# Two attention stages on one core: float32 q and k in slots of 16 columns, scores and maxima from row-tile products, and another last stage

## The chip, the core and the metric

The program runs on one core of a Trainium2 chip. The core has a matrix engine (PE, with its weight loads PEld), a vector engine (DVE), an activation engine (ACT), GpSimd (POOL), SyncE (SP), which issues most DMAs, and 16 DMA engines. PE writes to PSUM, eight banks of 512 float32 in each of 128 partitions. The metric is the device time of one execution in microseconds; less is better.

## What is computed

A two-layer network of attention and a mixture of experts, on x of 32 x 256 x 128. Each layer has an adaptive layer norm, attention with 16 heads of 8, a residual, a second norm and experts. Cut to the attentions, which the change is about:

```python
# first layer
q = rms_norm(split_heads(x @ w_q.T)); k = rms_norm(split_heads(x @ w_k.T)); v = split_heads(x @ w_v.T)
scores = jnp.einsum('bhqd,bhkd->bhqk', q, k) / jnp.sqrt(jnp.float32(dk))
scores = jnp.tanh(scores / SOFTCAP) * SOFTCAP                 # 50
probs = jax.nn.softmax(jnp.where(causal[None, None], scores, -jnp.inf), axis=-1)
y = jnp.einsum('bhqk,bhkd->bhqd', probs, v) ... @ w_o.T
# second layer: no norm of q and k, no tanh, so the softmax needs its row maxima
q, k, v = jnp.split(x @ w_attn, 3, axis=-1)
att = jnp.einsum('bhqd,bhkd->bhqk', q, k) * (1.0 / math.sqrt(HD))
att = jax.nn.softmax(jnp.where(causal[None, None], att, -jnp.inf), axis=-1)
```

The experts' results of the second layer are scaled by their gates, added, scaled by gb and added to x: the last stage.

## The kernel before

The program is a sequence: set-up; the first attention, a loop over 32 batches; routing; the first experts (71 tiles of 256 rows); the second attention, again 32 batches; routing; the second experts; the last stage. Engines run their own instruction lists and meet at semaphores.

A loop step b holds work of several batches: `stage(n, work)` is the work of batch b+n. The order in each engine's `step` is written by hand and is the order of its list: no engine passes a waiting instruction.

A batch has six chunks of scores: halves of eight heads, each with two chunks of four heads by 256 queries for the first 128 keys and one of eight heads by 128 queries for the other keys. A chunk fills two PSUM banks (1024 columns).

In the first attention `front_slots` (DVE) normalizes q and k and splits each float32 number into f16 high and low parts, in slots of 32 columns a head. `transposed_qk` (PE, L856) makes 16 transposes, `front_copies` (DVE, L1268 and L1272) copies the result to QT and KT, and `scores` (PE, L911) multiplies f16 with all 128 rows, alternating banks 0-1 and 2-3. ACT does tanh and exp (L678, L680), POOL the causal mask (L470), PE `values` in four 32-column tiles (L930, L932). The results go back through `transposed_o`, `back_values`, `transposed_y`, `projection` and `back_residual` (attn, L1341). `transposed_o(0)` waits for the logits of an earlier batch, which DVE copies behind `step_roots`, the chain of reciprocal square roots.

In the second attention `split` (DVE) makes three bf16 pieces of q and k, `fill_q` and `fill_k` (ACT) place them in slots of 64 columns, `maxima` (DVE, L1295 and L1297) reduces twelve banks of products (banks 4 and 5 in turn), `fill_maxima` splits the negated maxima into three pieces too, `transposed_qm` transposes q again with them, and `scores` then gives scores less their maxima.

In the last stage SP loads each batch's two expert rows and its gate row (L398, L399; four buffers), ACT scales (L795), DVE adds and multiplies (L1535 to L1538), ACT stores.

Of the kernel before, what the change touches and what calls it, by code (L numbers as in the profile page):

```python
# [15 lines left out]
P = 128  # L16
TB = S // P
NT = NB * TB
# [10 lines left out]
SLOT = (32, 64)  # L29
# [74 lines left out]
def adaln_kernel(nc, x, c_t, wmod, wqkv, wo, router, gate_b, exp0, exp1, out):  # L104
# [5 lines left out]
    with ExitStack() as ctx:  # L110
# [6 lines left out]
        def dram(name, shape, dt=f32):  # L117
# [18 lines left out]
        causal = sb("causal", [P, P], bf16)  # L136
        ps = ctx.enter_context(nc.psum_tensor("ps", [P, 8, 512], f32))
# [14 lines left out]
        pieces = sb("pieces", [P, 3, 512], bf16)  # L152
        ms = sb("ms", [P, 64])
        Qx = sb("Qx", [P, 2 * H * 64], bf16)
        Kx = sb("Kx", [P, 2 * H * 64], bf16)
        QT = [sb(f"QT{i}", [P, 8 * S], bf16) for i in range(2)]
        QTa = sb("QTa", [P, 8 * S], bf16)
        KT = [sb(f"KT{i}", [P, 2 * 8 * S], bf16) for i in range(2)]
# [13 lines left out]
        mxr = sb("mxr", [P, 3, 2 * H])  # L172


        iota_i = sb("iota_i", [P, 2 * NT + HI + NJ + 3 * E], i32)
# [19 lines left out]

        we = [probs_all[:, i * 1536:i * 1536 + max(W_E)] for i in range(4)]
# [3 lines left out]
              [KT[0][:, :].bitcast(f32)[:, i * 2 * D:(i + 1) * 2 * D].rearrange("p (s c) -> p s c", s=2) for i in range(8)]]  # L200
# [6 lines left out]
        yfin = [yin[0][:, :, :, :], yin[1][:, :, :, :]] + [QT[i][:, 0:8 * D].bitcast(f32).rearrange("p (k t c) -> p k t c", k=2, t=2)  # L207
                                                           for i in range(2)]
        gfin = [modG[0][:, :], modG[1][:, :], modF[0][:, 0:D], modF[1][:, 0:D]]
# [3 lines left out]

        final_dve = sem("final_dve")
        final_scaled = sem("final_scaled")
        final_used, final_in, stored = sem("final_used"), [sem(f"final_in{i}") for i in range(4)], sem("stored")
# [5 lines left out]
        for l in range(2):  # L222
            names = {}
            own = (("qk_psum", "tanh_done", "hidden_ready"),
                   ("pieces_dve", "slots_act", "tq_psum", "tk_psum", "qa_ready", "k_ready", "max_psum", "max_done", "m_ready",
                    "up_act", "z_ready", "mid_psum", "s_ready"))[l]
            for name in own + ("roots_dve", "front_dve", "front_pool", "xn_ready", "h_ready", "hT_psum", "hT_ready", "qkv_psum",
                               "qkv_ready", "slots_ready", "qk_ready", "v_ready", "score_psum", "exp_done", "masked",
# [14 lines left out]
        L[1]["combined"] = sem("combined")  # L243
        L[1]["y_in"] = [sem(f"y_in{i}") for i in range(2)]

        ROOTS = (22, 21)
        FRONT = (9, 7)
        PIECES = 4
        BACK = 2
        QK_STEPS = (5, 2)  # L250
        Q_SLOTS = ((0, 0, 3), (1, 3 * HD, 2), (2, 5 * HD, 1))
# [36 lines left out]
        def fours(eng, step):  # L288

            for p in range(4):  # L290
                step(Tile(0, p))
            with eng.Fori(1, NB // 4) as i:
                for p in range(4):
                    step(Tile(i, p))

# [8 lines left out]
        def heads(l):  # L304
            return P // SLOT[l]

        def chunk_blocks(c):

            half, kind = c // 3, c % 3
            if kind < 2:  # L310
                return [(i * S, S, half * 8 + kind * 4 + i, 0, 0) for i in range(4)]
            return [(i * P, P, half * 8 + i, 1, P) for i in range(8)]


        @block.sync
        def _(sp):
            sp.dma_start(wqkv_sb[:, :, :], wqkv.rearrange("l p n -> p l n")).then_inc(setup_dma, 16)
# [3 lines left out]
            sp.dma_start(probs[0][:, 0:1536].rearrange("p (l n) -> p l n", l=2),  # L321
                         wmod.rearrange("l p n -> p l n")).then_inc(setup_dma, 16)
            sp.dma_start(tanh[0][:, 0:2 * NB].rearrange("p (l n) -> p l n", l=2),
                         c_t.rearrange("l p n -> p l n")).then_inc(setup_dma, 16)

            sp.wait_ge(setup_dve, 12)
            for l in range(2):
# [1255 lines left out]
```

## Time and profile before

| | us |
|---|---|
| median of 3 runs (lowest, highest) | 2510.16 (2509.14, 2512.47) |
| the profiled execution | 2506.62 |
| its span | 2504.9 |
| busy: PE, DVE, ACT, POOL | 1790.9, 1676.5, 1297.1, 1265.7 |
| mean granted PE clock | 0.876 of 2.4 GHz |

The page divides the span into 40 slices of 62.6 us, and each digit is a busy share in tenths:

```profile
PE   3666676667447999847777877788777259999960
DVE  6988888889792221137888888888888773333325
DMA  1110111110004666620110110111100015665657
```

The slices show the sequence: first attention to slice 10 (DVE 8), routing, the first experts with DMA at 6, the second attention from slice 17 to 31 (DVE 8 again), routing, the second experts (PE 9), and the last stage in the last slice and a half. Busy time is no bound by itself: what matters is which wait ends last in a stage.

### The profile page before, as it was taken

The numbers are of one execution on the slowest core, as the hardware profiler recorded it, in microseconds if no ns is written. First come the engines' busy times: TensorE is split into PE (matmuls) and PEld (weight loads), VectorE is DVE, ScalarE is ACT, GpSimd is POOL, SyncE is SP. The second block draws the span as 40 slices with busy tenths as digits, with TensorE's granted clock in tenths as the row PEclk, the third lists the DMA queues.
The fourth block names the chain that finished last, engine by engine and source line by source line (L and its number), as shares of the span: only waits on it lengthen the run. The fifth ranks groups of instructions, "written<-read, shape, count | busy, mean of one in ns | idle before, by whom it ended". The sixth has DMA issues, their size and how long they took to land.

```text
span 2504.9 us, 53313 instructions
## 1 busy us (share of the span) xinstructions
PE 1790.9 (71%) x15866; PEld 1357.3 (54%) x15868; DVE 1676.5 (67%) x4715; ACT 1297.1 (52%) x2219; POOL 1265.7 (51%) x1620
## 2 busy tenths in 40 slices
PE   3666676667447999847777877788777259999960
PEld 1444454445325888825555555555555138888750
DVE  6988888889792221137888888888888773333325
ACT  2877787778352222215656556565565153333325
POOL 3444444544305444355665665656653116777750
PEclk7888888888658999979999899998999659999985
DMA  1110111110004666620110110111100015665657
GB/s 49 32 29 28 34 32 28 28 32 23 15 0 142 185 188 186 175 55 23 34 32 25 34 29 26 33 29 30 31 20 17 10 58 172 189 199 190 190 139 205
DMA packets 139049, 186.38 MB, mean 74 GB/s; under 512 B 19387, under 2 KB 111807, under 8 KB 138960
## 3 DMA queue, kind: packets, MB, share of 16 engines
q1 hardware_dynamic: 112528, 145.66, 19.1%
q0 software_dynamic: 17728, 35.43, 6.2%
q10 hardware_dynamic: 8704, 4.20, 0.6%
q8 instruction: 45, 0.74, 0.1%
q14 instruction: 44, 0.36, 0.1%
HBM read 154.73 MB, written 31.39 MB: 74 GB/s over the span
## 4 chain that ended last, share of the span: by engine, by line
DVE 36%; PE 32%; issue 11%; DMA 10%; ACT 6%; POOL 3%; DVEq 1%; SPq 1%; ACTq 0%; POOLq 0%
DMA probs_all<-exp 7%; PE ps L1069 7%; PE ps L1093 5%; PE ps L893 3%; PE ps L1079 3%; DVE mxr L1295 3%; DVE KT L1272 3%; PE ps L866 3%; ACT KT L667 2%; PE ps L839 2%; DVE roots L1153 2%; ACT Kx L653 2%; PE ps L911 2%; PE ps L895 2%; DVE roots L1154 1%
## 5 line engine op out<-in xcount | busy, mean ns | idle before, releaser
L470 POOL TENSOR_SCALAR_AFFINE_SELECT probs_all<-probs_all 128x512 f32<-128x512 f32 (+1 forms) x384 | 309.3, 806 | 434.1 <-ACT probs_all L682 276.1
L1069 PE MATMUL ps<-xT,probs_all 128*128 128x256 f32 x1136 | 281.1, 391 | 42.8 <-DMA probs_all<-exp 24.0
L1491 DVE COPY xT<-ps 128x256 f32<-128x256 f32 x142 | 60.3, 425 | 306.7 <-PE ps L1057 306.7
L911 PE MATMUL ps<-QT,KT 128*128 128x256 f16 (+3 forms) x2048 | 259.4, 265 | 7.0 <-DVE KT L1272 2.9
L682 ACT ACTIVATE probs_all<-ps 128x1024 f32<-128x1024 f32 x192 | 192.7, 1021 | 124.4 <-PE ps L911 123.7
L1069 PEld LDWEIGHTS ps<-xT,probs_all 128*128 128x128 f32 x1136 | 206.6, 192 | 83.1 <-issue 37.7
L893 PE MATMUL ps<-KT,QTa 128*128 128x128 bf16 (+1 forms) x1024 | 184.3, 251 | 66.2 <-ACT KT L667 40.4
L1093 PE MATMUL ps<-probs_all,tanh 128*128 128x128 f32 x1704 | 213.8, 275 | 1.8 <-DVE yo L1507 1.2
L911 PEld LDWEIGHTS ps<-QT,KT 128*128 128x128 f16 (+1 forms) x2048 | 176.0, 106 | 66.3 <-issue 41.2
L1093 PEld LDWEIGHTS ps<-probs_all,tanh 128*128 128x128 f32 x1704 | 207.4, 192 | 6.1 <-issue 1.5
L678 ACT ACTIVATE tanh<-ps 128x1024 f32<-128x1024 f32 x192 | 195.3, 1017 | 27.1 <-PE ps L911 25.4
L680 ACT ACTIVATE probs_all<-tanh 128x1024 f32<-128x1024 f32 x192 | 203.0, 1057 | 6.0
L590 POOL DMA_INDIRECT KT<-h_dram,gat_i x142 | 138.3, 974 | 130.3 <-DVE gat_i L1484 87.4
L767 ACT ACTIVATE tanh<-ps 128x1024 f32<-128x1024 f32 x71 | 72.7, 1023 | 242.6 <-PE ps L1093 220.6
L1295 DVE TENSOR_REDUCE mxr<-ps 128x2 f32<-128x512 f32 x256 | 164.5, 684 | 26.7 <-PE ps L895 26.7
L571 POOL DMA_INDIRECT xg<-h_dram,idx x142 | 136.4, 961 | 81.2 <-POOL idx L567 56.6
L893 PEld LDWEIGHTS ps<-KT,QTa 128*128 128x128 bf16 x1024 | 97.0, 98 | 138.8 <-DVE mxr L1295 58.0
L930 PE MATMUL ps<-probs_all,Vx 128*32 128x256 f32 x2048 | 169.8, 405 | 1.8 <-POOL probs_all L470 1.7
L599 POOL DMA_INDIRECT y_dram<-yo,sca_i x142 | 143.3, 1009 | 54.2 <-issue 38.1
L895 PE MATMUL ps<-causal,identb 128*128 128x128 bf16 x1024 | 168.9, 220 | 0.0
L944 PE MATMUL ps<-identf,oT 128*128 128x128 f32 x512 | 87.7, 298 | 106.7 <-DVE LG L1347 97.8
L500 POOL DMA_INDIRECT yin<-y_dram,yidx x128 | 127.5, 996 | 57.4 <-issue 30.8
(226 smaller groups left out, 4234.6 us busy)
## 6 DMA issues: line engine op xcount, KB each, us to landing
probs_all<-exp SPq DMA_DIRECT2D x71, 707.0 KB
probs_all<-exp SPq DMA_DIRECT2D x71, 512.0 KB
modB<-mod_dram SPq DMA_DIRECT2D x64, 192.0 KB, 3.0
y_dram<-yo SPq DMA_DIRECT2D x71, 128.0 KB
modF<-mod_dram SPq DMA_DIRECT2D x64, 128.0 KB, 3.3
h_dram<-hB SPq DMA_DIRECT2D x64, 128.0 KB, 2.8
X<-x SPq DMA_DIRECT2D x32, 128.0 KB, 2.4
yin<-y_dram SPq DMA_DIRECT2D x32, 128.0 KB, 3.0
```

The costliest lines, as they stand in the source:

```text
L470: nc.gpsimd.affine_select(out=v, in_=v, compare_op=ALU.is_ge, fill=0.0, base=0, pattern=[[0, v.shape[1]], [1, P]], channel_multiplier=-1). ...
L599: nc.gpsimd.indirect_dma_start(out=y_dram[1][:, :], out_offset=bass.IndirectOffsetOnAxis(sca_i[:, 2 * j + s_:2 * j + s_ + 1], 0), in_=yo[j ...
L678: nc.scalar.activation(tanh[c % 2][:, :], src, ACT.Tanh, scale=QK_SCALE / SOFTCAP).then_inc(q["tanh_done"], 1)
L680: nc.scalar.activation(dst, tanh[c % 2][:, :], ACT.Exp, scale=SOFTCAP).then_inc(q["exp_done"], 1)
L682: nc.scalar.activation(dst, src, ACT.Exp, scale=QK_SCALE).then_inc(q["exp_done"], 1)
L893: nc.tensor.matmul(ps[:, bank, col:col + n], QTa[:, g * S + qt * P:g * S + qt * P + P], kv[:, (i * ng + g) * S:(i * ng + g) * S + n], star ...
L895: last = nc.tensor.matmul(ps[:, bank, col + n - P:col + n], identb[:, :], causal[:, :], start=False, stop=True)
L911: last = nc.tensor.matmul(flat[:, col:col + n], kv[:, (i * ng + g) * S + kt * P:(i * ng + g) * S + kt * P + P], qv[:, g * S + q0:g * S + q ...
L930: nc.tensor.matmul(o, v, pr[:, g * 1024 + i * S:g * 1024 + (i + 1) * S], start=True, stop=False)
L1069: last = nc.tensor.matmul(o[:, f * ST:(f + 1) * ST], we[j.slot(4)][:, f * P:(f + 1) * P], xT[j.phase % 2][:, :], start=True, stop=True)
L1093: last = nc.tensor.matmul(ps[:, bank, s_ * P:(s_ + 1) * P], hid[j.phase % 2][:, h0 + f * ST + s_ * P:h0 + f * ST + (s_ + 1) * P], we[j.slo ...
L1295: ins = V.reduce_max(mxr[:, 0, H + 2 * m:H + 2 * m + 2], bank.rearrange("p (h n) -> p h n", h=2), AX.X)
```

## The change

q and k stay float32, so nothing is split. In the first attention the normalized q and k are transposed as they are (four float32 transposes, which replace sixteen), with the columns of the projection weights reordered once at the start (17 copies on POOL), so that each band of 32 rows holds four heads. `front_copies` copies q and writes four versions of k, each multiplied by a mask (`own_rows`) that leaves one head of a band. `scores_by_rows` multiplies one band of 32 rows at a time, the two bands of a half in turn, each into a bank of its own.

In the second attention a head's slot is 16 columns (8 of data, and one for the negated maximum in q, for 1.0 in k). ACT's `copy_slots` writes q and k from PSUM into the slots. `max_scores` makes six double banks of maxima products (banks 2 and 3), `maxima` reduces 1024 columns at a time and writes the negated maximum into the slot, and `clear_maxima` zeroes it again. Scores use banks 0 and 1 only. `fill_q`, `fill_k`, `split` and `fill_maxima` go away; `copy_qa` and `copy_qm` are on ACT, `copy_k` on DVE.

The last stage is unrolled, has eight buffers and one load a batch (the rows of a pair now lie side by side in y_dram), and all gates come in one DMA ahead of the second experts' weights. At the start wmod and c_t are loaded first.

```diff
+                def copy_slots(b):
+                    wait(act, q["tq_psum"], b.index(2, -2))
+                    act.wait_ge(q["qkv_psum"], b.index(2, 2))
+                    nc.scalar.activation(QKs[:, b.parity, :, :, :, 0:HD].rearrange("p t k h d -> p t (k h) d"),
+                                         ps[:, 4:6, 0:2 * D].rearrange("p t (h d) -> p t h d", d=HD), ACT.Copy).then_inc(q["qkv_ready"], 1)
...
+                def scores_by_rows(b, c):
...
+                        wait(pe, q["exp_done"], b.index(6, c))
...
+                    bank = 2 * (c % 2) if l == 0 else 0
...
+                            rows = slice(32 * (2 * half + i), 32 * (2 * half + i) + 32)
+                            if kind < 2:
+                                last = nc.tensor.matmul(ps[:, bank + i, v * S:(v + 1) * S], KTf[b.parity][rows, 2 * kind + v, 0:P],
+                                                        queries(2 * kind + v)[rows, :], start=True, stop=True)
...
+                    wait(pe, q["max_done"], b.index(6, m))
...
+                                nc.tensor.matmul(ps[:, 2 + i, v * S:(v + 1) * S], QTx[rows, kind * S + P:(kind + 1) * S],
+                                                 KTf[b.parity][rows, 2 * kind + v, :], start=v == 0, stop=False)
...
+                        last = nc.tensor.matmul(diagonal[:, :, diagonal.shape[2] - P:], identb[:, :],
+                                                causal[:, :].unsqueeze(1).to_broadcast([P, n, P]), start=False, stop=True)
...
                 def front_copies(b):
+                    V.tensor_copy(QTf[b.parity], ps[:, 5, 0:S]).then_inc(q["qk_ready"], 1)
+                    V.tensor_tensor(KTf[b.parity], ps[:, 5, S:2 * S].unsqueeze(1).to_broadcast([P, 4, S]),
+                                    own_rows[:, 0:4].unsqueeze(2).to_broadcast([P, 4, S]), ALU.mult).then_inc(q["qk_ready"], 1)
...
+                            ins = V.reduce_max(QKs[:, b.parity, 1, 0, 8 * kind + 4 * half:8 * kind + 4 * half + 4, HD],
+                                               ps[:, 2:4, :].rearrange("p r (v n) -> p (r v) n", v=2), AX.X, negate=True)
...
+                        stage(1, maxima, 3, 6)
+                        stage(2, copy_k)
+                        stage(1, clear_maxima)
...
+                if l == 1:
+                    sp.dma_start(gates, mod_dram[NB:2 * NB, 5 * D:6 * D].unsqueeze(0).to_broadcast([P, NB, D])).then_inc(gates_in, 16)
```

**Order on DVE, first attention**, from the normalizing product to attn, in the loop (qk, Qx and Kx are slots, ps is PSUM, KT_all holds the four masked versions of k). Before:

```order
L1225 TENSOR_TENSOR qk<-qkv,roots 128x512
L1232 CAST Qx<-qk 128x32x8
L1232 CAST Kx<-qk 128x32x8
L1236 TENSOR_TENSOR Qx<-qk,Qx 128x32x8
L1236 TENSOR_TENSOR Kx<-qk,Kx 128x32x8
L1238 COPY Qx<-Qx 128x32x8
L1238 COPY Kx<-Kx 128x32x8
L1332 RECIPROCAL rec<-ps 128x16
L1333 TENSOR_TENSOR y<-ps,rec 128x128
L1268 COPY QT<-ps 128x512
L1272 COPY KT<-ps 32x512 x4
L1341 TENSOR_TENSOR attn<-ps,modB 128x256
```

After:

```order
L1222 TENSOR_TENSOR qk<-qkv,roots 128x512
L1270 RECIPROCAL rec<-ps 128x16
L1271 TENSOR_TENSOR y<-ps,rec 128x128
L1232 COPY QT<-ps 128x256
L1233 TENSOR_TENSOR KT_all<-ps,own_rows 128x1024
L1279 TENSOR_TENSOR attn<-ps,modB 128x256
```

Six operations between L1225 and back_values are gone, and five copies have become two.

**Order on DVE, second attention**, the end of a step and the start of the next (mxr are the maxima, pieces the bf16 parts, QKx the new slots; stF and stB are statistics, the start of step_roots). Before:

```order
L1305 TENSOR_SCALAR mxr<-mxr 128x32
L1306 CAST Qx<-mxr 128x32
L1307 TENSOR_TENSOR mxr<-mxr,Qx 128x32
L1308 CAST Qx<-mxr 128x32
L1309 TENSOR_TENSOR Qx<-mxr,Qx 128x32
L1253 CAST pieces<-qkv 128x512
L1254 TENSOR_TENSOR qk<-qkv,pieces 128x512
L1316 COPY QT<-ps 128x512
L1319 MEMSET Qx 128x32 x3
L1258 CAST pieces<-qk 128x512
L1259 TENSOR_TENSOR pieces<-qk,pieces 128x512
L1193 BN_STATS stF<-X 128x6 x2
```

After:

```order
L1250 TENSOR_REDUCE QKx<-ps 128x4 x2
L1254 TENSOR_REDUCE QKx<-ps 128x2x2x2
L1240 TENSOR_TENSOR KT_all<-ps,own_rows 128x1024
L1260 MEMSET QKx 128x2x16
L1190 BN_STATS stF<-X 128x6 x2
L1190 BN_STATS stB<-X 128x6 x2
L1192 BN_AGGR mvF<-stF 128x2 x2
L1192 BN_AGGR mvB<-stB 128x2 x2
L1145 TENSOR_SCALAR roots<-mvF 128x2
L1145 TENSOR_SCALAR roots<-mvB 128x2
```

The splits no longer stand between the maxima and the statistics; copy_k of the batch after next and the clearing do.

**Order on PE, second attention**, from the transposes of q with its maxima to the first product for maxima of the next batch (identb and identf are identities, oT the values' result). Before:

```order
L866 MATMUL ps<-identb,Qx 128x128 x16
L833 MATMUL ps<-identf,hF 128x128 x2
L911 MATMUL ps<-QT,KT 128x256 x4
L839 MATMUL ps<-wqkv_sb,hT 128x384 x2
L911 MATMUL ps<-QT,KT 128x256 x4
L930 MATMUL ps<-probs_all,Vx 32x256 x4
L932 MATMUL ps<-probs_all,Vx 32x128 x4
L930 MATMUL ps<-probs_all,Vx 32x256 x4
L932 MATMUL ps<-probs_all,Vx 32x128 x4
L866 MATMUL ps<-identb,Qx 128x128 x16
L944 MATMUL ps<-identf,oT 128x128 x4
L911 MATMUL ps<-QT,KT 128x128 x8
```

After:

```order
L871 MATMUL ps<-identf,QKx 128x128 x8
L970 MATMUL ps<-router_sb,h2T 128x8 x2
L859 MATMUL ps<-QT,KT_all 128x256 x4
L871 MATMUL ps<-identf,QKx 128x128 x4
L931 MATMUL ps<-probs_all,Vx 32x256 x4
L933 MATMUL ps<-probs_all,Vx 32x128 x4
L931 MATMUL ps<-probs_all,Vx 32x256 x4
L933 MATMUL ps<-probs_all,Vx 32x128 x4
L859 MATMUL ps<-QT,KT_all 128x256 x4
L944 MATMUL ps<-identf,oT 128x128 x4
L898 MATMUL ps<-KT_all,QTa 128x256 x4
```

In the new order transposed_o(0) (L944) stands right ahead of the first max_scores (L898), with one score chunk fewer in between, and the transposes of k (L871, the second half of eight) have moved to the end of the step before.

## Rows read from the trace of the kernel before

**Rows 1.** Windows: length, busy per engine (records), clock, DMA share, GB/s.
```profile
300.00:600.00 300.00, 205.92 (x2125) 146.94 (x2122) 267.91 (x719) 234.64 (x298) 148.36 (x190) 0.87 0.11 30
1300.00:1700.00 400.00, 316.51 (x3551) 223.21 (x3550) 335.62 (x877) 233.53 (x407) 244.76 (x336) 0.92 0.12 31
2424.00:2505.00 81.00, 1.13 (x8) 0.97 (x8) 41.34 (x98) 40.88 (x128) 4.11 (x5) 0.53 0.66 181
```

**Rows 2.** One source line each: durations in ns, first and last start.
```profile
L678 ACT ACTIVATE tanh<-ps x192: 1004/1016/1031, 52.7 to 650.1; 128x1024 f32<-128x1024 f32 x192
...
L682 ACT ACTIVATE probs_all<-ps x192: 1000/1023/1032, 1140.9 to 1946.3; 128x1024 f32<-128x1024 f32 x192
```

**Rows 3.** Groups by form, 300 to 600 us: busy us, mean ns, idle before.
```profile
L680 ACT ACTIVATE probs_all<-tanh 128x1024 f32<-128x1024 f32 x94 | 99.4, 1057 | 3.0
L678 ACT ACTIVATE tanh<-ps 128x1024 f32<-128x1024 f32 x94 | 95.6, 1017 | 8.0 <-PE ps L911 7.2
```

**Rows 4.** Timeline, first attention: start, length, instruction, idle before it.
```profile
306.88 0.70 DVE L1232 CAST Qx<-qk 128x256 f16<-128x256 f32 x1
...
310.47 0.21 DVE L1238 COPY Kx<-Kx 128x256 f16<-128x256 f16 x1
...
311.62 0.69 DVE L1268 COPY QT<-ps 128x512 int32<-128x512 int32 x1
...
315.09 0.42 DVE L1341 TENSOR_TENSOR attn<-ps,modB 128x256 f32<-128x256 f32 x1
...
322.73 0.17 DVE L1347 COPY LG<-ps 128x16 f32 x1
```

**Rows 5.** Timeline of PE, 318.6 to 320.0 us.
```profile
318.54 0.62 PE L930 MATMUL ps<-probs_all,Vx 128*32 128x256 f32 x8
318.97 0.41 PE L932 MATMUL ps<-probs_all,Vx 128*32 128x128 f32 x8
319.31 0.62 PE L911 MATMUL ps<-QT,KT 128*128 128x128 f16 x8
```

**Rows 6.** Groups by form, first expert stage, 800 to 1000 us.
```profile
L1069 PE MATMUL ps<-xT,probs_all 128*128 128x256 f32 x377 | 92.6, 388 | 15.9 <-DMA probs_all<-exp 14.9 <-issue 0.9
L1093 PE MATMUL ps<-probs_all,tanh 128*128 128x128 f32 x752 | 91.7, 275 | 0.0
```

**Rows 7.** Groups by form, second attention, 1300 to 1700 us.
```profile
L1295 DVE TENSOR_REDUCE mxr<-ps 128x2 f32<-128x512 f32 x124 | 79.6, 684 | 10.5 <-PE ps L895 10.5
...
L1297 DVE TENSOR_REDUCE mxr<-ps 128x4 f32<-128x512 f32 x62 | 40.0, 687 | 3.6
...
L1280 DVE COPY QTa<-ps 128x1024 int32<-128x1024 int32 x15 | 18.4, 1225 | 10.9 <-PE ps L866 10.7
```

**Rows 8.** Waits, second attention: us in total, times, longest.
```profile
ACT probs_all L682 <- PE ps L911: 59.8, 31, 2.6
```

**Rows 9.** Timeline of DVE, second attention.
```profile
1418.56 0.49 DVE L1193 BATCH_NORM_STATS2 stF<-X 128x6 f32 x2 [0.56 <-DVE pieces L1259]
...
1423.01 0.17 DVE L1347 COPY LG<-ps 128x16 f32 x1 [0.23 <-DVE roots L1155]
```

**Rows 10.** Window of one stretch of the first attention, with PEclk.
```profile
304.00:309.00 5.00, 4.92 (x15) 3.34 (x16) 4.52 (x11) 1.96 (x4) 3.35 (x4) 0.50 0.00 0
```

**Rows 11.** Timeline of PE in that stretch.
```profile
304.08 1.12 PE L944 MATMUL ps<-identf,oT 128*128 128x128 f32 x4 [3.43 <-DVE LG L1347]
```

**Rows 12.** Timeline of ACT at the start of the program.
```profile
9.39 0.26 ACT L615 ACTIVATE tanh<-tanh 128x64 f32<-128x64 f32 x1 [7.30 <-DMA tanh<-c_t]
```

**Rows 13.** Timeline of PE at the start of the second expert stage.
```profile
2059.70 1.22 PE L1069 MATMUL ps<-xT,probs_all 128*128 128x256 f32 x2 [0.52 <-DVE xT L1491]
```

**Rows 14.** Timeline of DVE in the last stage.
```profile
2440.04 0.43 DVE L1535 TENSOR_TENSOR QT<-QT 128x256 f32<-128x256 f32 x1 [0.27 <-ACT QT L795]
...
2441.70 0.43 DVE L1535 TENSOR_TENSOR QT<-QT 128x256 f32<-128x256 f32 x1 [0.32 <-ACT QT L795]
```

**Rows 15.** Waits in the last stage.
```profile
ACT yin L795 <- DMA modG<-mod_dram: 25.0, 14, 11.7
```

More of the change, by code:

```diff
@@ L302, in gathers, with head_at @@
             return j.turn + (1 + (l * len(range(j.phase, NJ, NXG[0])) if j.phase < NXG[0] else 0))
[L304 to L312, printed above, removed]
+        def head_at(half, g, i):
+            return g * 1024 + (i % 2) * 512 + (i // 2) * S, 2048 + (i % 2) * 512 + (2 * g + i // 2) * P
         @block.sync
         def _(sp):
-            sp.dma_start(wqkv_sb[:, :, :], wqkv.rearrange("l p n -> p l n")).then_inc(setup_dma, 16)
+            sp.dma_start(probs[0][:, 0:1536].rearrange("p (l n) -> p l n", l=2),
+                         wmod.rearrange("l p n -> p l n")).then_inc(mod_in, 16)
+            sp.dma_start(tanh[0][:, 0:2 * NB].rearrange("p (l n) -> p l n", l=2),
+                         c_t.rearrange("l p n -> p l n")).then_inc(mod_in, 16)
+            sp.dma_start(wqkv_as_given, wqkv.rearrange("l p n -> p l n")).then_inc(setup_dma, 16)
             sp.dma_start(wo_sb[:, :, :], wo.rearrange("l p n -> p l n")).then_inc(setup_dma, 16)
@@ L867, in slots_transposed @@
+                def slots_transposed(b, k, bank, done):
+                    for g in range(2):
+                        for t in range(2):
+                            src = QKs[:, b.parity, t, k, g * 8:(g + 1) * 8, :].rearrange("p h n -> p (h n)")
+                            last = nc.tensor.transpose(ps[:, bank, g * S + t * P:g * S + (t + 1) * P], src, identf[:, :])
                     last.then_inc(done, 1)
                 def transposed_q(b):
-                    pe.wait_ge(q["slots_act"], b.index(12, 6))
@@ L887, in max_scores @@
[L887 to L895 removed]
+                    if m == 0:
+                        pe.wait_ge(q["qa_ready"], b.index(1, 1))
+                        pe.wait_ge(q["k_ready"], b.index(1, 1))
@@ new lines, in max_scores @@
+                    wait(pe, q["max_done"], b.index(6, m))
+                    half, kind = MAXIMA[m]
+                    n = 2 if kind < 2 else 4
+                    for v in range(n):
+                        for i in range(2):
+                            rows = slice(32 * (2 * half + i), 32 * (2 * half + i) + 32)
+                            if kind < 2:
+                                nc.tensor.matmul(ps[:, 2 + i, v * S:(v + 1) * S], QTx[rows, kind * S + P:(kind + 1) * S],
+                                                 KTf[b.parity][rows, 2 * kind + v, :], start=v == 0, stop=False)
+                            else:
+                                nc.tensor.matmul(ps[:, 2 + i, v * P:(v + 1) * P], QTx[rows, (v // 2) * S:(v // 2) * S + P],
+                                                 KTf[b.parity][rows, v, 0:P], start=v == 0, stop=False)
@@ L1231, in front_slots @@
-                    xs = [t_[:, 0:2 * H * SLOT[0]].bitcast(f16).rearrange("p (t h n) -> p t h n", t=2, h=H) for t_ in (Qx, Kx)]
-                    c.link(*[V.tensor_copy(xs[i][:, :, :, 0:HD], s[:, :, i]) for i in range(2)])
-                    low = (2 * HD, HD)
-                    high = (HD, 2 * HD)
-                    for i in range(2):
-                        V.tensor_tensor(xs[i][:, :, :, low[i]:low[i] + HD], s[:, :, i], xs[i][:, :, :, 0:HD], ALU.subtract).then_inc(q["front_dve"], 1)
@@ L1311, in copy_qm, with clear_maxima @@
[L1311 to L1322 removed]
+                def clear_maxima(b):
+                    dve.wait_ge(q["tq_psum"], b.index(2, 2))
+                    V.memset(QKs[:, b.parity, :, 0, :, HD], 0.0).then_inc(q["cleared"], 1)
```

470 lines of the change are left out of this document (192 added, 278 removed).

## The prediction

> **What bounds the kernel now.** I read the windows over the steady part of each stage first, then first and last starts of the softmax operations, then groups and waits inside the two attention stages, then the timeline of one period. The reader should see three things.
>
> First, 1400 of the 2505 us are the two attention loops, 32 batches each. The first tanh starts at 52.7 and the last at 650.1, so 597 us hold 31 periods and 14 to 18 us of the last batch: 18.7 us a period. The second stage's exponentials run from 1140.9 to 1946.3 [rows 2], 26 us a period (26.5 in its middle).
>
> Second, in the first attention DVE is the bound: busy 268 of 300 us [rows 1]. In the timeline [rows 4] the split of q and k into f16 high and low parts fills 306.88 to 310.7 and the copies of QT and KT 311.6 to 315.1. attn starts at 315.09 only because these copies stand ahead of it; the projection it reads was issued at about 313.1, so it is some 1.25 us late.
>
> Third, in the second attention DVE is busy 336 of 400 us [rows 1], and the maxima are its largest group: 186 reductions, 120 us [rows 7].
>
> **The unit prices.** A float32 product with full rows is two records. They cost 246 ns a record for 256 columns and 122 ns for 128 (busy by count, [rows 6]), so 0.49 and 0.24 us a product. Four products side by side in 32-column tiles cost together what one costs: eight L930 records, four products of 256 columns, start at 318.54 and the next group at 318.97, 0.43 us [rows 5]. The change puts two products side by side in 32-row tiles. The trace has no such pair. Bounds: 0.43 us for a pair of 256 columns (as the column tiles) and 0.98 (one after the other, [rows 6]). I take 0.43, the nearer form. A chunk of scores (4 products of 256, or 8 of 128) is then 0.87 us of PE, and 1.75 to 1.95 if in turn; a chunk of eight f16 products is 0.62 today with its tail [rows 5], 0.44 without it. A change of tile shape costs about 0.12 us: L932's eight records stream for 0.22, and L911 starts 0.34 us behind them [rows 5].
>
> The Trainium skill (TensorE: Matmul & The Clock Gate, Part 3, Packing small matmuls) states that weight loads overlap running products only when the row group differs, and that four row tiles of 512 columns gave 3.07 times. The column tiles of this trace reach the whole factor of four [rows 5]. By that page a pair would cost 0.56 rather than 0.43 us, an estimate from the page that is in none of the sums.
>
> **First attention.** DVE loses six conversions, subtractions and copies of slots (3.6 us), the copy of QT and the four of KT (3.5) [rows 4]. It gains a 128x256 copy from PSUM (0.42, as attn, [rows 4]) and a 128x1024 masked product (bounds 1.07, the part of the 1024-element copy that grows with its length, and 2.8, the four KT copies; I take 1.22, the copy L1280 of [rows 7]). Net -5.5 us: DVE falls from 18.7 to about 13 us a period and is no bound. PE gains 6 x 0.43 for scores and 12 shape changes (1.4), and loses 12 of 16 transposes (-0.4). What is late next is a loop through all engines. From the end of attn to the copied router logits 7.4 us (mean squares, statistics, roots; 315.5 to 322.9, [rows 4]), unchanged; transposed_o 0.6; qkv products 1.28; a chunk of scores with latency 1.15; on ACT two tanh-exp pairs 4.1 (1.02 + 1.06 each, [rows 3]) and copy_y 0.4; projection 0.7; attn 0.4. Sum 16.0. ACT alone is busy 235 of 300 us [rows 1], 14.6 a period. Today the same loop has 1.25 us of DVE delay, and PE runs at half clock in it: granted 0.50 from 304 to 309 [rows 10], after it had stood for 3.43 us until the logits at 304.08 [rows 11]. With the logits 1.25 us sooner and a longer chunk ahead, that gap is about 1.4 us, so I take the clock as mostly full. Forecast 16.6 (0.6 for what a walk misses); bounds 16.0 and, all at half clock, 18.4. 2.1 x 31 = **-65 us** (-84 to -9).
>
> **Second attention.** DVE loses both splits (2.3), QTa and KT (1.2 each, as [rows 7]), QT (0.7), five small operations on the maxima (2.8) and 12 reductions of 512 elements at 0.68 [rows 7]. It gains six reductions of 1024 elements (bounds 1.07 and 2 x 0.68; taken 1.2) and one masked K (1.22). Net about -8 us, and ACT loses some 6 us of slot filling. Yet this does not shorten the period, because a new loop takes its place. The DVE order puts copy_k and clear_maxima between the last maximum and step_roots; PE's transposed_o(0), ahead of the first max_scores, waits for the logits behind step_roots, and scores 2 and all later chunks stand behind it. Maxima have banks 2 and 3 only, so each max_scores waits for the reduction before it. From the end of the transposes of Q with its maxima: transposes of K 0.65, copy_k 1.25, clear and gap 0.65, statistics to logits 4.6 (1418.56 to 1423.18, [rows 9]), transposed_o 0.5; maxima 0: 2.7 (0.87 row products, 0.2 shape changes, 0.2 diagonal, 0.2 latency, 1.2 reduction); maxima 1: 2.6; maxima 2, qkv products, transposes of y and a score chunk 4.0; maxima 3, projection, attn and reduction 3.6; maxima 4: 2.6; maxima 5: 2.8; transposes of Q 0.5. Sum 26.5, which is today's period. With 0.5 for what is missed, 27.0: 0.5 x 30 = **+15 us**. Bounds: 24.7, if the logits are there when asked for (-54), and 28.5, if PE's wait of some 2.4 us for them drops the clock for the products behind (+60). ACT's wait for scores, 60 us in 400 today [rows 8], grows.
>
> **Start, experts, last stage.** The start: the Silu runs at 9.39 when c_t, the sixth transfer, is in [rows 12]; as second, without wqkv and wo ahead, **-3** (0 to -4). POOL's 17 rearranging copies, none larger than the 0.4 us copy of V, end long before its first work on a batch; were they not hidden they would cost under 7 us. The second expert stage: one DMA of all gates (32 x 64 KB, 2.1 MB) goes ahead of the first weights on SP's queue; at 181 GB/s (the last stage's rate, [rows 1]) 11.6 us, of which some 3 are free, since the first product at 2059.70 waits for xT and not for weights [rows 13]: **+8** (0 to +12). The last stage takes 74 us (2431 to 2505), 2.3 a batch. ACT waited 25.0 us for gates in half its buffers [rows 15]; that is gone, as is a seventh of the bytes, and loads run eight deep. Next in line are DVE at 1.66 a batch [rows 14] and ACT with four scalings and a store; at 1.9 a batch **-13** (-5 to -22).
>
> **Sum**: -65 + 15 - 3 + 8 - 13 = -58. It is made against the profiled execution (2506.6 us, 1.7 around its span of 2504.9) and gives 2448.6; the median of the runs is 3.5 higher, 2510.2, so 2452. I say **2450**.
>
> **Rivals.**
> 1. *The second loop is shorter than walked* (chance 0.17): the logits are not waited for and the period is 24.7. For it: DVE has 8 us less work. Against: the order of copy_k, step_roots and transposed_o. 69 less: 2381.
> 2. *The clock falls in the gaps* (0.09): PE waits once a period for the logits, and today such a wait brings 0.50 [rows 10, 11]. First stage 18.4 (-9), second 28.5 (+60): 2510 - 9 + 60 - 8 = 2553, slower. It decides from a gap of some 2.4 us: the clock fell that long after PE's last product.
> 3. *Weight loads of a pair do not overlap* (0.08). Full-array products of 128 columns run at 0.11 to 0.12 us with a weight load each [rows 6], so a pair would need four such slots, 0.44: hidden behind 256 columns (0.43), not behind 128 (0.22). Two chunks in six cost 0.87 more: +1.2 a period in the first stage, +3.5 in the second: 2510 - 8 - 28 + 120 = 2594. Against: the 32-column weight loads do overlap, or [rows 5] would read longer.
> 4. *Row pairs run in turn* (0.07), the change doesn't do what it says. Each chunk +0.9: a period of 20 in the first stage (+40), +9 in the second (+270): 2810.
>
> The forecast's case has 0.59, its own range 2405 to 2500. Over the cases: below 2375 lies only the far end of rival 1, above 2550 most of rivals 2 to 4: **2375 to 2550**. A difference below 0.2% (5 us) can't be told from none. Faster: rival 1 and 0.56 of the forecast's case, 0.73. Same 0.02. Slower: rivals 2 to 4 and the rest, 0.25.
>
> **What would show it.** In the first stage DVE's busy share down to 7 tenths and a tanh period near 16.6; if 18, look at the granted clock. Two row-tile products of 256 columns starting together and the next pair 0.43 us later confirm the price; 0.9 refutes it. In the second stage a period near 27, PE waiting before transposed_o for the logits, and max_scores for reductions of 1.2 us; a period under 25.5, or that wait elsewhere, refutes the loop. The first expert product of the second stage 8 us later against its gather; the last stage near 61 us. The forecast fails most easily by the price of the pair: 12 chunks of a period of the second stage hang on it.

## The result, and the profile after

The changed kernel takes 2588.36 us (median of 4 runs, 2582.44 to 2596.45) beside 2511.31 for the kernel before on the same chip: a ratio of 1.031 (95% interval 1.027 to 1.034). It is slower by 3%, where 2450 was forecast. The profiled execution has a span of 2589.9 us against 2504.9.

The page after, PE, its clock and DVE in 40 slices of 64.7 us, in tenths:

```profile
PE   4888888873699984989999999999999646999980
DVE  6666666659412112444444444444445592333326
PEclk7999999985799996688777788777789757999995
```

DVE has fallen from 8 to 6 tenths in the first attention and from 8 to 4 in the second, as meant. But the second attention (slices 16 to 31) is longer, PE is busy 9 tenths of it, and PE's clock is at 7 or 8 tenths, where it was granted 0.92 before [rows 1]. Two windows (length; busy of PE, PEld, DVE, ACT, POOL; clock, DMA share, GB/s) and the first and last starts of tanh and of the second stage's exponentials:

```profile
300.00:500.00 200.00, 178.38 (x1906) 121.76 (x1905) 133.62 (x445) 178.12 (x231) 111.38 (x145) 0.98 0.14 37
1300.00:1700.00 400.00, 362.92 (x3034) 247.82 (x3036) 185.61 (x499) 126.10 (x189) 196.27 (x273) 0.80 0.09 24
```

```profile
L667 ACT ACTIVATE tanh<-ps x192: 1004/1017/1026, 46.1 to 562.0; 128x1024 f32<-128x1024 f32 x192
L671 ACT ACTIVATE probs_all<-ps x192: 1024/1024/1027, 1052.7 to 2037.4; 128x1024 f32<-128x1024 f32 x192
```

With [rows 2] this splits the difference. From first to last start, tanh took 597.4 us and takes 515.9; the second stage's exponentials took 805.4 and take 984.7. The other stages are bounded by these rows after (the first expert product of the second stage, and xT, the copy of the gathered rows, which before started for the last time at 2413.7):

```profile
2158.35 3.75 PE L1065 MATMUL ps<-xT,probs_all 128*128 128x256 f32 x8 [4.18 <-DMA probs_all<-exp]
```

```profile
L1429 DVE COPY xT<-ps x142: 410/425/426, 681.2 to 2514.8; 128x256 f32<-128x256 f32 x142
```

| stretch | before | after | difference | forecast |
|---|---|---|---|---|
| start to first tanh | 52.7 | 46.1 | -6.6 | -3 |
| first attention, tanh | 597.4 | 515.9 | -81.5 | -65 |
| last tanh to first exponential | 490.8 | 490.7 | -0.1 | 0 |
| second attention, exponentials | 805.4 | 984.7 | **+179.3** | +15 |
| last exponential to first expert product | 113.4 | 120.95 | +7.5 | +8 |
| that product to the last xT | 354.0 | 356.4 | +2.4 | 0 |
| last xT to the end | 91.2 | 75.1 | -16.1 | -13 |

The sum is +84.9, and the spans differ by 85.0. All of the miss, and more, is in one line. This is a piece of that stage, PE's timeline (start, length, instruction, wait before it), and the clock in three windows of it:

```profile
1515.03 1.84 PE L901 MATMUL ps<-KT_all,QTa 32*128 32x128 f32 x16 [1.10 <-DVE QKx L1250]
...
1517.76 1.08 PE L931 MATMUL ps<-probs_all,Vx 128*32 128x256 f32 x8
...
1524.30 0.64 PE L931 MATMUL ps<-probs_all,Vx 128*32 128x256 f32 x8
...
1528.42 0.66 PE L944 MATMUL ps<-identf,oT 128*128 128x128 f32 x4 [1.55 <-DVE LG L1285]
1529.01 2.07 PE L898 MATMUL ps<-KT_all,QTa 32*128 32x256 f32 x8
```

```profile
1516.00:1522.00 6.00, 6.00 (x51) 3.61 (x48) 1.23 (x1) 1.24 (x3) 3.85 (x4) 0.50 0.18 44
1530.00:1534.00 4.00, 4.00 (x26) 2.54 (x22) 2.19 (x5) 0.33 (x1) 0.00 (x0) 0.50 0.00 0
1523.00:1528.00 5.00, 3.87 (x52) 2.35 (x48) 4.39 (x23) 3.13 (x4) 0.66 (x1) 1.00 0.00 0
```

The reader should see the same group twice: L931 takes 1.08 us at 1517.76 and 0.64 at 1524.30. Two waits of a period, 1.10 us for a reduction and 1.55 for the logits, are each followed here by a stretch granted 0.50, 1.2 of 2.4 GHz. In most of the periods between them the wait for the logits is 1.10 or 1.11 us, and the clock behind it stays at 1.00:

```profile
1304.14 0.63 PE L944 MATMUL ps<-identf,oT 128*128 128x128 f32 x4 [1.11 <-DVE LG L1285]
```

```profile
1305.00:1318.00 13.00, 12.44 (x114) 8.92 (x112) 7.26 (x13) 5.06 (x8) 7.98 (x11) 1.00 0.16 40
```

The waits themselves are small: over 400 us they are

```profile
PE ps L944 <- DVE LG L1285: 16.6, 13, 1.6
PE ps L901 <- DVE QKx L1250: 12.6, 12, 1.1
PE ps L898 <- DVE QKx L1250: 7.7, 12, 0.7
```

37 us, under 3 a period. From the starts of copy_y in the trace, batch by batch, periods of 29.2 and 35.5 us alternate in most of the middle of the stage, 32.1 on average over the 21 middle periods; before they were 25.4 to 27.3, 26.4 on average. Where they alternate, so do the waits of 1.55 and 1.11 us for the logits.

### The profile page after: what moved, and what is told of

The parts are those of the page before. It is cut to its first block, busy times and chain, and to the rows that moved or that the text cites. A ratio compares the mean times of both kernels' runs of the same rounds, so it can differ in the third digit from the quotient of the medians.

```text
span 2589.9 us, 52354 instructions
## 1 busy us (share of the span) xinstructions
PE 2119.5 (82%) x16764; PEld 1547.1 (60%) x16764; DVE 1252.8 (48%) x3823; ACT 1112.9 (43%) x1835; POOL 1243.9 (48%) x1632
## 4 chain that ended last, share of the span: by engine, by line
PE 54%; DVE 15%; issue 10%; DMA 8%; ACT 8%; POOL 2%; DVEq 1%; ACTq 1%; SPq 0%; POOLq 0%
PE ps L1065 7%; PE ps L859 6%; PE ps L898 6%; DMA probs_all<-exp 6%; PE ps L1089 5%; ACT tanh L667 5%; PE ps L905 4%; PE ps L901 4%; PE ps L931 4%; PE ps L827 4%; PE ps L1075 3%; DVE QKx L1250 3%; PE ps L944 2%; PE ps L862 2%; PE ps L871 2%
## 5 line engine op out<-in xcount | busy, mean ns | idle before, releaser
L482 POOL TENSOR_SCALAR_AFFINE_SELECT probs_all<-probs_all 128x512 f32<-128x512 f32 (+1 forms) x384 | 303.8, 791 | 593.7 <-ACT probs_all L671 401.4
L671 ACT ACTIVATE probs_all<-ps 128x1024 f32<-128x1024 f32 x192 | 196.7, 1024 | 354.2 <-PE ps L862 185.1
L859 PE MATMUL ps<-QT,KT_all 32*128 32x256 f32 x2048 | 310.9, 423 | 3.5 <-DVE KT_all L1233 1.6
L1250 DVE TENSOR_REDUCE QKx<-ps 128x4 f32<-128x1024 f32 x128 | 156.6, 1224 | 200.6 <-PE ps L905 200.5
L859 PEld LDWEIGHTS ps<-QT,KT_all 32*128 32x128 f32 x2048 | 187.6, 196 | 71.7 <-issue 53.0
L595 POOL DMA_INDIRECT QKx<-h_dram,gat_i x142 | 138.5, 975 | 130.9 <-DVE gat_i L1422 88.0
L898 PE MATMUL ps<-KT_all,QTa 32*128 32x256 f32 x1024 | 172.0, 461 | 29.8 <-DVE QKx L1250 27.8
L676 ACT ACTIVATE oT<-ps 128x512 f32<-128x512 f32 x128 | 75.8, 593 | 270.9 <-PE ps L933 270.9
L931 PE MATMUL ps<-probs_all,Vx 128*32 128x256 f32 x2048 | 187.6, 443 | 1.0 <-POOL probs_all L482 1.0
L754 ACT ACTIVATE tanh<-ps 128x1024 f32<-128x1024 f32 x71 | 72.7, 1024 | 241.9 <-PE ps L1089 210.1
L862 PE MATMUL ps<-QT,KT_all 32*128 32x128 f32 x2048 | 165.5, 305 | 0.5 <-ACT probs_all L671 0.5
L862 PEld LDWEIGHTS ps<-QT,KT_all 32*128 32x128 f32 x2048 | 139.5, 206 | 25.7 <-issue 20.9
```

Source lines behind the costliest of these rows:

```text
L482: nc.gpsimd.affine_select(out=v, in_=v, compare_op=ALU.is_ge, fill=0.0, base=0, pattern=[[0, v.shape[1]], [1, P]], channel_multiplier=-1). ...
L671: nc.scalar.activation(dst, src, ACT.Exp, scale=QK_SCALE).then_inc(q["exp_done"], 1)
L859: last = nc.tensor.matmul(ps[:, bank + i, v * S:(v + 1) * S], KTf[b.parity][rows, 2 * kind + v, 0:P], queries(2 * kind + v)[rows, :], star ...
L862: last = nc.tensor.matmul(ps[:, bank + i, v * P:(v + 1) * P], KTf[b.parity][rows, v, P:S], queries(v)[rows, P:S], start=True, stop=True)
L898: nc.tensor.matmul(ps[:, 2 + i, v * S:(v + 1) * S], QTx[rows, kind * S + P:(kind + 1) * S], KTf[b.parity][rows, 2 * kind + v, :], start=v ...
L931: nc.tensor.matmul(o, v, pr[:, first:first + S], start=True, stop=False)
```

## The experiments

My theory after the result: the walked loop of 27.0 us is right at full clock, and some 5 us a period are what products at half clock behind the two waits cost. The rival: PE simply has more work than I walked.

**Keep PE busy in the waits.** Products whose results nobody reads fill the waits: eight ahead of transposed_o(0), two ahead of max_scores 4, four ahead of max_scores 5. The other two kernels have one of the two places alone.

```diff
+                def warm_logits(b):
+                    pe.wait_ge(q["k_ready"], b.index(1, 1))
+                    for _ in range(8):
+                        nc.tensor.matmul(ps[:, 5, :], identb[:, :], causal[:, :].unsqueeze(1).to_broadcast([P, 4, P]), start=True, stop=True)
...
+                        stage(1, warm_logits)
                         stage(-1, transposed_o, 0)
...
+                        stage(2, warm_maxima, 2)
                         stage(1, max_scores, 4)
...
+                        stage(2, warm_maxima, 4)
                         stage(1, max_scores, 5)
```

> Second attention only, against the changed kernel: bf16 products of 512 columns whose results nobody reads are put into PE's waits, eight ahead of transposed_o(0) (the wait for the logits) and two and four ahead of max_scores 4 and 5 (waits for reductions). Clock theory: the period of 31.2 us is the walked loop of about 27 and some 4 us in which PE's products run at half clock behind those two waits; with PE kept busy the granted clock stays near full, the period falls to 27 to 28 and the time to 2460 to 2490. Rival, work theory: the period is long because PE has more work than I walked; then the filler (14 products, 3 us at full clock) lengthens it or leaves it, 2590 to 2680.

> Only the eight filling products ahead of transposed_o(0). Clock theory: the half-clock stretch behind the wait for the logits goes (some 2 us a period), the one behind max_scores 5 stays: 2520 to 2550. Work theory: 2588 or up to 50 more.

> Only the filling products ahead of max_scores 4 and 5 (two and four). Clock theory: the half-clock stretch from max_scores 5 to transposed_qm goes (some 2 us a period): 2510 to 2550; the wait for the logits may grow a little since it comes sooner. Work theory: 2588 or up to 40 more.

Measured: 2463.65 (ratio 0.980, 0.978 to 0.982) with both, 2531.02 (1.009, 1.007 to 1.011) with the logits' wait filled, 2551.14 (1.015, 1.013 to 1.018) with the maxima's, 1 us above its expected range. Of the kernel with both, the window, the exponentials, and PE's timeline round the filling products (L919, L913):

```profile
1300.00:1700.00 400.00, 393.64 (x3752) 264.07 (x3750) 215.02 (x578) 146.61 (x221) 229.82 (x320) 1.00 0.10 29
```

```profile
L671 ACT ACTIVATE probs_all<-ps x192: 1023/1023/1026, 1054.5 to 1912.9; 128x1024 f32<-128x1024 f32 x192
```

```profile
1504.99 1.13 PE L859 MATMUL ps<-QT,KT_all 32*128 32x256 f32 x8
1505.95 1.03 PE L898 MATMUL ps<-KT_all,QTa 32*128 32x256 f32 x8
...
1510.92 1.03 PE L919 MATMUL ps<-causal,identb 128*128 128x512 bf16 x4
1512.18 1.16 PE L901 MATMUL ps<-KT_all,QTa 32*128 32x128 f32 x16 [0.24 <-DVE QKx L1265]
1513.27 0.60 PE L905 MATMUL ps<-causal,identb 128*128 128x512 bf16 x2
...
1521.39 1.90 PE L913 MATMUL ps<-causal,identb 128*128 128x512 bf16 x8
```

```profile
1522.14 0.17 DVE L1300 COPY LG<-ps 128x16 f32 x1 [0.23 <-DVE roots L1166]
```

Three us of products that nobody reads, added to each period, make the kernel 125 us faster. The order of the other work is the same; the clock is 1.00 for 0.80, and the same L901 takes 1.16 for 1.84. The period is 27.2 to 27.4, where the walk at full clock said 27.0. The work theory falls. The stage is 858.4 us: filling the waits took 126 of the 179 us away. That is net of what the filler itself costs: the logits are copied at 1522.31, and transposed_o starts at 1523.13, 0.82 us later (0.71 in every other period), where it started 0.06 to 0.15 us behind the copy without the filler.

Each filler alone gives less than half (57 and 37, together 94): the clock over the same 400 us is 0.90 with the logits' wait filled and 0.83 with the maxima's. In the second, a wait of 1.11 to 1.13 us for the logits is followed by half clock in every period, where a wait of that length kept 1.00 in the changed kernel:

```profile
1517.06 0.66 PE L956 MATMUL ps<-identf,oT 128*128 128x128 f32 x4 [1.12 <-DVE LG L1299]
...
1519.03 2.08 PE L862 MATMUL ps<-QT,KT_all 32*128 32x128 f32 x16
```

1.12 us of waiting, and 2 us after it the same kind of block takes 2.08 in place of 1.16.

**Take the cause of the waits away: order alone.** One kernel moves transposed_k ahead of max_scores 5 on PE and, on DVE, copy_k between the last two reductions and clear_maxima behind the logits; another leaves PE alone and moves copy_k and clear_maxima behind the logits.

```diff
                         stage(-3, back_logits)
+                        stage(0, clear_maxima)
...
-                        stage(1, maxima, 3, 6)
+                        stage(1, maxima, 3, 5)
                         stage(2, copy_k)
-                        stage(1, clear_maxima)
+                        stage(1, maxima, 5, 6)
...
+                        stage(2, transposed_k)
                         stage(1, max_scores, 5)
...
-                        stage(2, transposed_k)
```

> Order alone, no filler: transposed_k stands ahead of max_scores 5 on PE, copy_k between the reductions 4 and 5 on DVE, and clear_maxima behind the logits. It takes copy_k, the clearing and the transposes of k (some 2 us) out of the stretch between the last maximum and the logits. Loop theory (the chain maxima, statistics, logits, transposed_o, maxima sets the period): period down by 2 to 4 us, as the wait for the logits and its drop of the clock go too: 2460 to 2530. If the loop is not the bound, but PE's own work: 2570 to 2590.

> The changed kernel with one move on DVE and nothing on PE: copy_k and clear_maxima stand behind the logits instead of ahead of the statistics. The logits come 1.9 us sooner, but the first max_scores now waits for copy_k behind them. Loop theory: the wait ahead of transposed_o(0) loses 1.9 us and comes back partly (1.25 of copy_k beside 0.5 of transposes) ahead of max_scores 0: the loop shortens by 1 us, and if the two smaller gaps leave the clock up there, by 1 to 2 more: 2500 to 2555. Clock theory in its simple form (only the length of the longest wait counts): longest wait below 1.5 us, full clock behind it, 2520 to 2540. If the order on DVE doesn't matter: 2588.

Measured: 2419.1 (0.964, 0.962 to 0.966) for the first, 2468.21 (0.985, 0.984 to 0.987) for the second; both are below what I expected. The first in its window and at its three waits:

```profile
1300.00:1700.00 400.00, 372.23 (x3800) 260.40 (x3799) 224.33 (x614) 155.70 (x236) 249.81 (x348) 1.00 0.11 31
```

```profile
1509.74 1.13 PE L898 MATMUL ps<-KT_all,QTa 32*128 32x256 f32 x8 [0.72 <-DVE QKx L1250]
...
1512.51 1.16 PE L901 MATMUL ps<-KT_all,QTa 32*128 32x128 f32 x16 [0.66 <-DVE QKx L1250]
...
1516.64 0.61 PE L970 MATMUL ps<-router_sb,h2T 128*128 128x8 f32 x4 [0.41 <-ACT h2T L686]
```

The wait for the logits is gone, and three waits of 0.41 to 0.72 us a period leave the clock at 1.00. The period is 25.5. In the second kernel the logits' wait is gone too, and waits of 0.56 or 0.72 and 1.10 stay. Half clock comes with the wait of 1.10 in 10 of the 15 periods between 1300 and 1700 us and not in the others; the period is 27.0 us on average, at a clock of 0.94.

So both terms were real: the loop through copy_k and clear_maxima, which the walk had named, and the clock, which it had left out.

**Cover the small waits too.** Four kernels on top of the first, each with further rearrangements.

```diff
-                        stage(1, maxima, 2, 3)
+                        stage(1, maxima, 2, 4)
                         stage(-1, back_residual)
...
                         stage(0, scores_by_rows, 0)
+                        stage(-3, router_logits)
...
-                        stage(-2, router_logits)
```

> On top of the early transposes and copy of k (2419): attn stands behind the reduction 3 on DVE and router_logits behind the next step's first score chunk on PE. The three waits of PE in a period there are 0.72 (max_scores 4), 0.66 (max_scores 5) and 0.41 us (router_logits). If PE is the bound and its waits are what is left: 0.72 and 0.41 go, 1.1 x 31 = 34 less, 2385. If the loop still binds and the waits only move: 2410 to 2425.

Measured 2439.19 (0.972, 0.969 to 0.975), above both expected values: 20 us slower than without these moves, 19 by the ratios. Router_logits had been the cover of another wait. PE's timeline where it stood:

```profile
1508.15 1.13 PE L859 MATMUL ps<-QT,KT_all 32*128 32x256 f32 x8 [0.95 <-ACT QT L656]
...
1511.95 1.08 PE L931 MATMUL ps<-probs_all,Vx 128*32 128x256 f32 x8
```

The wait for the copy of q is 0.95 us now, 4 us behind one of 0.66, and half clock follows it here. It does not in each period: over the 400 us the clock is 0.94.

> The one before, and the score chunks 4 and 5 one place later (each between two max_scores), so that 1.4 to 1.7 us of products stand between max_scores 4 and 5 instead of 0.85. PE-bound theory: the last wait of 0.66 goes too, the period is PE's own 23.4 us: 2365. If ACT's or POOL's later end of the chunks delays values(0) and the transposes of q: 2390 to 2420.

Measured 2433.78 (0.971, 0.969 to 0.973), again above both expected ranges: the wait of max_scores 5 went, the one for q stayed at 0.95 and 0.99 us, with half clock behind some of them. Then the order of the end of a step was changed, with values(0) in two halves:

```diff
-                        stage(0, values, 0)
+                        stage(0, values, 0, (0,))
+                        stage(-2, router_logits)
                         stage(1, transposed_qm)
+                        stage(0, values, 0, (1,))
```

> The early copy of k (2419) with all of its small waits given cover: attn behind the reduction 3, score chunks 4 and 5 one place later, copy_h2 ahead of copy_o on ACT, router_logits ahead of the transposes of q with the maxima, and the second half of values(0) behind them, so that the copy of q (0.95 us of waiting in the two kernels before) runs beside 1.05 us of products. If PE's waits of 0.7 to 1 us are what costs (themselves and, two close together, the clock): full clock, a period of 23.4 us instead of 25.0, 2365 to 2380. If another engine takes the place (POOL's mask of a later chunk, ACT's exponentials): 2400 to 2430.

Measured 2484.25 (0.991, 0.989 to 0.992), a miss, and its own fault: on ACT copy_o(0) stood ahead of copy_qm, so that the copy of q now waited for the second half of values(0).

```profile
1522.75 1.13 PE L859 MATMUL ps<-QT,KT_all 32*128 32x256 f32 x8 [1.38 <-ACT QT L656]
...
1525.68 1.08 PE L931 MATMUL ps<-probs_all,Vx 128*32 128x256 f32 x8
```

> The one before, with the gates loaded under the routing (8 to 10 us less, as measured) and, in the first attention, two works moved: values(1) of the batch before and its copy ahead of the second score chunk, transposed_y ahead of the transposes of q and k, and copy_y ahead of the fifth softmax. ACT is busy 0.89 there and waits 1.3 us a period for scores that stand behind PE's waits for the copies of y (0.94) and of the values (0.72). If ACT is the bound once these go: 16.4 to 15.2 us a period, 37 less; together 45 less than the kernel before. If the loop through the statistics binds instead: only the 8 to 10 of the gates.

Measured 2497.76 (0.996, 0.994 to 0.999): 14 us slower than the one before, where up to 45 less was expected. Moving values(1) ahead of the second chunk brought PE to router_logits before ACT had copied h2, a new wait of 1.12 us in each period of the first attention, and its clock fell from 0.98 to 0.90:

```profile
300.00:500.00 200.00, 186.19 (x1844) 128.31 (x1836) 125.78 (x439) 170.34 (x223) 101.04 (x140) 0.90 0.13 35
```

```profile
405.23 0.61 PE L972 MATMUL ps<-router_sb,h2T 128*128 128x8 f32 x4 [1.12 <-ACT h2T L687]
```

**The version that results.** The last two correct the order on ACT (copy_qm ahead of copy_o(0)) and load the gates under the routing; the second also moves transposed_y and copy_y in the first attention. The order on ACT, against the kernel that took 2484.25:

```diff
                         stage(-2, copy_h2)
+                        stage(1, copy_qm)
                         stage(0, copy_o, 0)
-                        stage(1, copy_qm)
```

> The kernel with all small waits covered (2484), whose ACT order had copy_o(0) ahead of copy_qm, so that the copy of q waited for the second half of values(0) and PE stood 1.38 us a period ahead of the first score chunk, with half clock behind it; here copy_qm comes first, and the gates are loaded under the routing. Wait-and-clock theory: no wait of PE above 0.4 us is left, the clock stays full, the period is PE's own 23.4 us: 2484 - 27.7 x 31 + 23.4 x 31 - 9 = 2342 to 2370. If the half clock has another cause than these waits: 2450 or more.

> The one before, with only this in the first attention: transposed_y ahead of the transposes of q and k on PE, copy_y ahead of the fifth softmax on ACT. PE's wait of 0.94 us ahead of the projection goes, and attn comes some 1 us sooner in the loop through statistics and logits. If that wait costs: 0.3 to 0.8 us a period, 10 to 25 less than the kernel before. If ACT (busy 0.89) or a new wait of PE for the copy of h2, with a drop of the clock, takes its place: 0 to 20 more.

Measured: 2377.81 (0.948, 0.945 to 0.951), 8 us above its range, and **2350.6 (0.936, 0.934 to 0.939)**, 27 us less again and faster than both kernels. Of the second, the windows and the two softmax operations:

```profile
300.00:500.00 200.00, 191.15 (x2070) 130.76 (x2070) 147.04 (x477) 190.57 (x249) 120.88 (x156) 0.99 0.13 37
1300.00:1700.00 400.00, 398.93 (x3969) 269.87 (x3968) 240.78 (x632) 165.46 (x246) 261.33 (x362) 1.00 0.12 32
```

```profile
L668 ACT ACTIVATE tanh<-ps x192: 1005/1017/1026, 45.5 to 528.0; 128x1024 f32<-128x1024 f32 x192
L672 ACT ACTIVATE probs_all<-ps x192: 1024/1024/1028, 1015.9 to 1798.4; 128x1024 f32<-128x1024 f32 x192
```

PE is busy 399 of 400 us: the period of 24.4 us is its own work, where I expected 23.4. The first attention goes from 515.9 to 482.5 (15.35 a period), with ACT busy 191 of 200 us: attn came sooner in the loop through the statistics, and its wait had cost, as the first of the two expectations had it. One of the last periods of the second attention was 31.3 us in this execution, 20.6 in the kernel without the last move. Both have the same wait of 1.10 us there, ahead of L899; here (at 1763.19) the clock is 0.50 for the 22 us behind it, and in the other kernel (at 1798.30) it stays at 1.00.

**The gates alone.**

```diff
+                if l == 1:
+                    sp.wait_ge(q["score_psum"], 6 * NB)
+                    sp.dma_start(gates, mod_dram[NB:2 * NB, 5 * D:6 * D].unsqueeze(0).to_broadcast([P, NB, D])).then_inc(gates_in, 16)
                 sp.wait_ge(q["index_ready"], 2)
```

> The changed kernel with the load of all gates issued when the last scores are done, under the routing, instead of ahead of the second experts' first weights. Queue theory: the first expert product comes 7 to 8 us sooner and waits for its gathered rows, not for weights: 2588 to 2580. If the later start of the experts came from the routing or the gathers and not from the queue: no change.

Measured 2578.28. The medians of this kernel and the changed one are 10 us apart, but the medians of the kernel before, beside which each ran, are 6 apart as well: by the ratios, 1.029 (1.027 to 1.031) and 1.031, the gain is 4 us and within the intervals. (The later expectations that speak of 8 to 10 took the medians.) The trace is finer:

```profile
2153.83 3.73 PE L1066 MATMUL ps<-xT,probs_all 128*128 128x256 f32 x8 [0.52 <-DVE xT L1430]
```

The first product waits for xT again and no longer for weights, and comes 117.2 us after the last exponential (2036.6) in place of 120.95. So 3.7 us of the 7.5 were the queue; the other 3.8 stay when the gates are gone from it.

## Why the prediction was wrong, point by point

**The period of the second attention is the step that failed.** I gave the walked sum, 26.5, plus 0.5, every term at full clock. Its length was right: 27.2 to 27.4 once the clock is kept up, of which the filler ahead of the logits costs some 0.65, so that the sum of 26.5 stands even without the reserve of 0.5. In part that is luck: clearing and gap were priced at 0.65 and the statistics start at once behind copy_k, which made up for maxima 1, 4 and 5, at 2.7, 2.7 and 3.0 us for 2.6, 2.6 and 2.8. What was left out is that waits that the walk itself contained are followed by half clock: 32.1 a period in place of 27.3, 126 us in the stage. The rest of the 179, the filler's cost with it, is 53 us (858.4 less 805.4), also more than 15. By the starts of copy_y, 18 of them lie in the 21 middle periods (27.3 for 26.4), as forecast in kind; 29 lie in the first four and the last six, which the kernel before ran through in 25.8 us and less, down to 11.6, and the new order in 27.2, down to 17.6; 6 before the first and behind the last copy_y. The forecast counted middle periods alone.

**Rival 2 had the mechanism, with the wrong condition and price.** It put the decision at a wait of 2.4 us, from one place of the first attention [rows 10, 11], and only the products behind the logits at half clock. The runs show the fall behind waits of 1.10 and 1.12 us, though not behind all of them, and none where 0.72, 0.66 and 0.41 are the only ones. The trace of before had a nearer place, in the stage itself: L866 waits 1.88 us and L833 0.80, and the clock behind them is 0.50, until it is back at 1423. Two periods later the same two waits leave it at 1.00.

```profile
1414.10 1.07 PE L866 MATMUL ps<-identb,Qx 128*128 128x128 bf16 x16 [1.88 <-DVE Qx L1309]
...
1416.38 0.66 PE L833 MATMUL ps<-identf,hF 128*128 128x128 f32 x2 [0.80 <-ACT QT L660]
...
1466.80 1.07 PE L866 MATMUL ps<-identb,Qx 128*128 128x128 bf16 x16 [1.88 <-DVE Qx L1309]
```

```profile
1417.00:1421.00 4.00, 4.00 (x13) 2.08 (x10) 3.06 (x16) 3.15 (x10) 2.45 (x3) 0.50 0.25 57
1468.00:1475.00 7.00, 5.61 (x65) 3.57 (x64) 5.21 (x25) 6.02 (x14) 4.29 (x5) 1.00 0.15 37
```

A clock of 0.92 in [rows 1] was the mean of this. My reading is that, with PE busy 317 of 400 us and DVE 336, it cost little, since DVE set the pace, and that the change made PE the engine that is waited for, so the same fall moved onto the path; no run tests the first half of this on the kernel before. I gave this case 0.09, and its first half (18.4 in the first attention) did not happen. The Trainium skill (TensorE: Matmul & The Clock Gate, A second HAM failure mode: psum-queue depth-cycling) tells of a kernel whose short waits between groups of products made the clock swing between its two levels and cost throughput. The trace agrees: windows of 0.50 and 1.00 within one period.

**The first attention**: right in mechanism and sign. -81.5 for -65; copy_y starts 16.2 or 16.4 us apart in most of the stage, for 16.6 forecast, inside its bounds, and DVE is at 134 of 200 us, the 7 tenths of the forecast.

**The price of a pair of row tiles.** Two blocks that follow each other in one tile shape show it: in the kernel with both fillers the L859 at 1504.99, eight records and two pairs, is followed by L898 0.96 us later, so 0.48 a pair. I took 0.43. The Trainium skill (TensorE: Matmul & The Clock Gate, Part 3, Packing small matmuls) would give 0.56, by my estimate from its figures; the trace lies between. Over 12 chunks the period has some 1 us more of PE than I walked. Rivals 3 and 4 fall: the 16 records of L901 at 1512.18, four pairs of 128 columns, take 1.09 us to the next start with the change of shape, 0.27 a pair where rival 3 wanted 0.44, and pairs in turn would take twice as long. The masked K copy (1.22 taken) is 1.23, the reduction (1.2) is

```profile
L1250 DVE TENSOR_REDUCE QKx<-ps 128x4 f32<-128x1024 f32 x50 | 61.2, 1224 | 78.3 <-PE ps L905 78.3
```

**Rival 1**, a shorter second loop, did not happen in this order. It does in another: 25.5 us a period with copy_k out of the stretch to the logits, at full clock.

**Start, gates, last stage.** The Silu starts at 5.61 us, 3.8 earlier than in [rows 12], for -3, and the first tanh 6.6. The gates cost 3.7 for 8; the total between the stages, +7.5, agreed by an unnamed 3.8. The last stage: from the first scaling (2535.0, before 2435.3) to the end are 54.9 us for 69.6, so -14.7 for -13.

## What to carry to other kernels

Once PE is the engine that is waited for, a wait of about 1 us on it, once or twice a period, can cost half clock behind it and not only itself: here 3 us of waiting brought 5 us more. Look in the timeline of the kernel before for waits with 0.50 behind them, in the very stage, before a walk is summed at full clock; the shortest is a sign and no bound, since it was 1.82 us there and shorter after the change. A move that fills one wait must be followed to what it had covered before: two of these kernels lost 15 to 20 us to a copy on ACT that a product of 0.6 us had hidden, and a third 65 to the same copy queued behind another.

## What was not expected of the hardware

The clock fell behind waits of 1.10 and 1.12 us (full to 0.50 within some 2 us of products behind them), and of 0.95 us with one of 0.66 shortly before; it stayed at 1.00 with 0.72, 0.66 and 0.41 in a period of 25.5. The length of one wait doesn't decide it: waits of 1.10 us (the one for the logits in most second periods of the changed kernel, the one for a reduction in 5 of 15 periods of the kernel with copy_k late) and even of 1.88 (before, at 1466.80) left it at 1.00. In the changed kernel it also fell 1.3 us behind a wait of 0.72, before the next wait: the two L964 records take 0.58 us here, and 0.38 at 1319.17, at full clock.

```profile
1353.57 1.13 PE L898 MATMUL ps<-KT_all,QTa 32*128 32x256 f32 x8 [0.72 <-DVE QKx L1250]
...
1354.86 0.58 PE L964 MATMUL ps<-identf,hB 128*128 128x128 f32 x2
```

And 3 us of unread products in each period made a kernel 5% faster (2588 to 2464) with nothing else changed. What decides whether the clock falls these runs don't settle, nor why the two lengths of the wait for the logits, and with them the periods of 29.2 and 35.5 us, alternate in the changed kernel.
